# Two layers of attention and experts on one core: the second batch's gates, shared chunks and attention front moved to other places in the order of work

### Which function is being tuned?

```python
x = x + _L0_attn_ref(_layernorm(x), ...)  # latent attention, 8 heads
x = x + _L0_ffn_ref(_layernorm(x), ...)   # gates, 2 of 8 experts per token + a shared expert, width 352
x = x + _L1_attn_ref(_layernorm(x), ...)  # causal attention, 16 heads of 8, rotary
x = x + _L1_ffn_ref(_layernorm(x), ...)   # 2 of 8 experts chosen per batch

# _L0_ffn_ref
shared = _ffn(xf, shared_gate, shared_up, shared_down)
probs = softmax(xf @ gate_w.T);  topw, topi = top_k(probs, 2);  topw /= topw.sum(-1)
x_out = shared + sum_e _ffn(xf, expert_e) * weight_of_e
# _L1_attn_ref
q, k, v = split(x @ w_qkv);  q, k = rope(q), rope(k)
attn = softmax(where(causal, q @ k.T * scale, min));  out = (attn @ v) @ w_out
```

### What does the change do?

The gate logits of batch 2 are now followed at once by the first routed block. The ranks, slots, block experts and shares are computed by VectorE within blocks 0 to 7, and the scatter of batch 2 follows from there. Shared chunks 2 and 3 stand at the last block and behind it, between the staging of unit 0's stacks. Of the maxima only 36 pieces of unit 0 stand ahead of the first step; its other four, and all others, are woven into the steps, and the last four of each unit fall into its own first step. The rows of maxima are split and turned in two halves. The gather of batch 2 comes behind the staging of units 0 and 1. The fronts of chunks 2 and 3 lie within units 0 and 1: VectorE mixes and norms one or two operations at a piece, GpSimd does the norm's last product (second_xn) and the rotary (second_rope), TensorE turns and multiplies at steps 6 to 9. GpSimd also clears both key stacks, of which VectorE cleared one.

```diff
+MX1_FIRST = len(MX1) - HG
+MX1_HALF = MX1_FROM[0, 0]
+SPLIT1_STEP = (MX1_HALF + HG - 1) // HG
 NSTACK1 = 2 * (HG + 1)
 STACK1_KEYS = {0: (1, 1, 0), 1: (1, 1, 2), 4: (2, 0, 0), 5: (2, 0, 2)}
 
 
 
 
-FRONT_ADD, FRONT_RSTD, FRONT_XN, FRONT_TURN, FRONT_QKV, FRONT_ROPE = (31, 36), (32, 37), (33, 38), (34, 39), (35, 40), (39, 44)
-
-SECOND_ADD, SECOND_TURN, SECOND_QKV, SECOND_ROPE = (11, 21), (14, 25), (17, 28), (30, 39)
+FRONT_MIX, FRONT_STATS, FRONT_RSTD, FRONT_XN = ((33, 34), (39, 40)), (35, 41), (36, 42), (37, 43)
+FRONT_TURN, FRONT_QKV, FRONT_ROPE = (37, 43), (38, 44), (43, 46)
+
+FRONT_QKV_UNIT = {(6, 1): 0, (7, 1): 1, (8, 0): 2, (9, 1): 3}
+SECOND_FRONT = {2: (4, 2), 3: (20, 1)}
+RANKS_AT, COUNTS_AT, SLOTS_AT, EXPERTS_AT, SHARES_AT = (0, 1), 2, 4, 5, (6, 7)
 
 LAST_NORM_ORDER = (0, 2, 1, 3)
 NEWTON = 3
...
@@ -378,7 +387,18 @@
             h, c = i // QH, i % QH
             g = HP * ((c + pp) % 2) + h
             return slice(DC * g, DC * (g + 1))
-        XT_BANK, FRONT_BANK, ROUTE_BANKS, XNT1_BANKS, OUT_BANKS = 7, 6, (7, 6), (0, 1, 6, 7), (2, 2, 4, 5)
+        XT_BANK, ROUTE_BANKS, XNT1_BANKS, OUT_BANKS = 7, (7, 6), (0, 1, 6, 7), (2, 2, 4, 5)
+        DOWN_BANKS = (4, 5, 4, 4)
+        FRONT_BANKS = (6, 6, TURN1_BANK, TURN1_BANK)
+
+        def max1_bank(u, s):
+            return (MAX1_BANKS_FIRST if u == 0 and s < MX1_HALF else MAX1_BANKS)[s % 2]
+
+        def silu_pt(n):
+            return pt[:, 6 + n % 2 if n < 6 else n % 2, :]
+
+        def hidden_pt(n):
...
-                if b:
-                    pool.wait_ge(mix_add, NT)
                 for i in range(2):
                     pool.wait_ge(y_store[i], 16 * (b + 1) * NQ // 2)
-                for i in range(TS):
-                    for k in range(TOPK):
-                        nc.gpsimd.indirect_dma_start(
-                            gathered[:, i, k, :], None, ys[b],
-                            bass.IndirectOffsetOnAxis(ap=slot_i[:, b, k, i:i + 1], axis=0),
-                            ).then_inc(gathered_in[b * TS // TC + i // TC], 16)
+                for c in range(QH * b, QH * (b + 1)):
+                    if c == 1:
+                        pool.wait_ge(scattered[1], 16 * TOPK * TS)
+                    if c == 2:
+                        pool.wait_ge(mix_add, TC * TOPK)
+                    if c == 3:
+                        pool.wait_ge(eu_mm, 3 * NCH)
+                    for t in range(TC):
+                        for k in range(TOPK):
+                            i = c % QH * TC + t
+                            nc.gpsimd.indirect_dma_start(
+                                gathered[c][:, t, k, :], None, ys[b],
+                                bass.IndirectOffsetOnAxis(ap=slot_i[:, b, k, i:i + 1], axis=0),
+                                ).then_inc(gathered_in[c], 16)
...
+            def second_xn(c):
+                pool.wait_ge(norm_step, (c + 1) * N_NORM)
+                pool.wait_ge(norm_turn, c)
+                for t in range(TC):
+                    nc.gpsimd.tensor_scalar(xn[:, t, :], x[:, c * TC + t, :], mv[:, c % 2 * TC + t, 0:1],
+                                            norm[:, c % 2, 3, t:t + 1], ALU.subtract, ALU.mult).then_inc(norm_xn, 1)
...
+
             pool.wait_ge(consts, N_CONST)
             pool.wait_ge(xs_zero, 16 * B * (-(-NB * D // (TS * P))))
-            nc.gpsimd.memset(kstage[0][:, :, :, 3 * DH:3 * DH + 2].bitcast(F32), 1.0).then_inc(consts, 1)
-            pool.wait_ge(consts, N_CONST + 1)
-
+            nc.gpsimd.memset(kstage[0][:, :, :, 3 * DH:3 * DH + 2].bitcast(F32), 1.0).then_inc(stage_fixed, 1)
+            pool.wait_ge(x_turn, Q_ALL)
+            nc.gpsimd.memset(kstage[1][:].bitcast(F32), 0.0).then_inc(stage_fixed, 1)
+            pool.wait_ge(bu_mm, N_ALL)
+            nc.gpsimd.memset(qstage[1][:].bitcast(F32), 0.0).then_inc(stage_fixed, 1)
+            pool.wait_ge(stage_fixed, 3)
+            nc.gpsimd.memset(kstage[1][:, :, :, 3 * DH:3 * DH + 2].bitcast(F32), 1.0).then_inc(stage_fixed, 1)
+            nc.gpsimd.memset(key_stack1[0].bitcast(F32), 0.0).then_inc(keys_zero[0], 1)
+            nc.gpsimd.memset(key_stack1[1].bitcast(F32), 0.0).then_inc(keys_zero[1], 1)
+            pool.wait_ge(stage_fixed, 4)
+
+            pool.wait_ge(rope_step, 2 * (NCH // B) - 1)
+            stage_keys(0, 0)
             pool.wait_ge(rope_step, 2 * (NCH // B))
+            stage_queries(0, 0)
             pool.wait_ge(v_out, TS)
             pool.wait_ge(v_ones, 1)
-            stage_keys(0, 0)
-            stage_queries(0, 0)
             stage_values(0, 0)
-            gather(1)
-            pool.wait_ge(x_turn, Q_ALL)
-            pool.wait_ge(bu_mm, N_ALL)
-            nc.gpsimd.memset(key_stack1[1].bitcast(F32), 0.0).then_inc(keys_zero[1], 1)
-            nc.gpsimd.memset(kstage[1][:].bitcast(F32), 0.0).then_inc(consts, 1)
-            nc.gpsimd.memset(qstage[1][:].bitcast(F32), 0.0).then_inc(consts, 1)
-            pool.wait_ge(consts, N_CONST + 3)
-            nc.gpsimd.memset(kstage[1][:, :, :, 3 * DH:3 * DH + 2].bitcast(F32), 1.0).then_inc(consts, 1)
-            pool.wait_ge(consts, N_CONST + 4)
             stage_keys(1, 1)
             stage_queries(1, 1)
             stage_values(1, 1)
+            gather(1)
 
             for u in range(U1):
-                if u + 2 < U1:
-                    if u == 0:
-                        pool.wait_ge(rope_step, 2 * NCH)
-                        pool.wait_ge(v_out, NT)
+                if u + 2 < U1 and u != U1 // B - 2:
                     stage_keys(u + 2, u % 2)
                 for k in range(K1_FIRST):
                     mask(u, k)
+                    if u == U1 // B - 2 and k == 0:
+                        second_rope(3, 0)
+                if u == U1 // B - 2:
+                    stage_keys(u + 2, u % 2)
+                    second_rope(3, 1)
                 if u + 2 < U1:
                     stage_queries(u + 2, u % 2)
                 if u and u + 1 < U1:
...
+                if i == N_ALL - 1:
+                    shared_silu(2, [0])
                 block_h_T(i)
+                if i == N_ALL - 1:
+                    shared_silu(2, [1])
                 if i:
                     block_y(i - 1)
                 for c in range(NCH // B):
...
+                            max_rows1(u, pp, 1)
+                        if k == K1 - 1 and g == 0 and s:
+                            max_rows1(u + 1, 1 - pp, 0)
+                        if u < 2 and (k, g) == (6, 0):
+                            front_turned(2 + u)
+                        if u < 2 and (k, g) in FRONT_QKV_UNIT:
+                            front_qkv(2 + u, FRONT_QKV_UNIT[k, g])
                     if k == 0 and not first:
                         context1_T(u - 1, 1)
                     if k == K1_FIRST:
                         context1_T(u, 0)
 
+            front_qkv(1, 2)
+            shared_silu(2, [2])
+            front_qkv(1, 3)
+            shared_silu(3)
             act.wait_ge(keys_zero[0], 1)
             for n in range(2):
                 for r in range(HG):
                     stack_keys(0, 0, n, r)
                 stack_queries(0, 0, n)
-            for c in range(NCH // B, NCH):
-                front_turned(c)
-                for t in range(TC):
...
-            shared_up(2)
-            shared_down(2)
-            expert_counts(1)
-            shared_up(3)
-            shared_down(3)
 
 
...
                 if i == 0:
-                    pe.wait_ge(moe_add, NCH)
+                    pe.wait_ge(moe_add, B)
+                if i == N_ALL - 1:
+                    shared_up(2, [0])
                 block_h_turns(i)
+                if i == N_ALL - 1:
+                    shared_up(2, [1])
                 if i:
                     block_down(i - 1)
+                if i == COUNTS_AT:
+                    expert_counts(1)
                 for c in range(NCH // B):
                     if i == FRONT_TURN[c]:
                         if c == 0:
...
+            def second_front_at(u, k, end):
+                c = 2 + u
+                if u < 2 and (k, end) == (6, 0):
+                    pe.wait_ge(stacked, (u + 2) * NSTACK1 + HG)
+                    front_turn(c)
+                if u < 2 and (k, end) in FRONT_QKV_UNIT:
+                    t = FRONT_QKV_UNIT[k, end]
+                    if t == 1:
+                        pe.wait_ge(stacked, (u + 2) * NSTACK1 + (HG + 1))
+                    if t == 3:
+                        pe.wait_ge(m1_rows, u * 2 + 3)
+                    front_qkv(c, t)
+
             def unit1(u, pp, first=False, s=True, t=True):
                 def piece(k, r):
...
-                            scores_max1(u + 1, 1 - pp, n)
-                    elif t:
-                        scores_max1(u + 2, pp, n - len(MX1))
-
+                        scores_max1(u, pp, n)
+                    elif s:
+                        scores_max1(u + 1, 1 - pp, n - len(MX1))
+
+                front = u < 2
                 for k in range(K1):
```

(185 more changed lines are left out.)

208 lines of the change are left out of this document (111 added, 97 removed).

### What does the profiler show before the change?

The page is one execution under the profiler, slowest core; times in us unless marked ns, Lnnn a source line. Parts: engine busy times, 40 slices in busy tenths (PEclk is TensorE's granted clock), DMA queues, the critical chain, the costliest instruction groups (busy, mean ns, idle before and its releaser), DMA issues.

```text
span 973.9 us, 13788 instructions
## 1 busy us (share of the span) xinstructions
PE 820.4 (84%) x4634; PEld 481.5 (49%) x4634; DVE 609.0 (63%) x1551; ACT 517.1 (53%) x891; POOL 359.2 (37%) x395
## 2 busy tenths in 40 slices
PE   5899999999999887769967942579999999999858
PEld 2354344344444334549966831355555555554336
DVE  6957768667677356543314657967777777775061
ACT  3245566565565752215634620247767766776632
POOL 3425666567466558060050065021331331221100
PEclk9968999999999898899997965769999999999979
DMA  9300000000000001011221120000000000000001
GB/s 343 126 1 1 1 1 1 1 1 1 1 1 1 1 14 52 0 55 44 63 79 28 41 82 14 0 1 1 2 1 1 1 2 1 1 1 1 1 0 44
DMA packets 22494, 24.60 MB, mean 25 GB/s; under 512 B 3320, under 2 KB 19834, under 8 KB 22171
## 3 DMA queue, kind: packets, MB, share of 16 engines
q1 hardware_dynamic: 19752, 18.10, 5.7%
q0 software_dynamic: 2048, 4.20, 1.5%
q10 hardware_dynamic: 626, 1.43, 0.4%
HBM read 14.54 MB, written 9.18 MB: 24 GB/s over the span
## 4 chain that ended last, share of the span: by engine, by line
PE 59%; DVE 24%; ACT 5%; issue 4%; another core or an unknown queue 4%; POOL 3%; DMA 1%; ACTq 0%; SPq 0%; DVEq 0%; POOLq 0%
PE ps L1448 8%; PE ps L1486 6%; PE ps L1108 6%; PE ps L1116 5%; PE ps L1469 5%; DVE ps L2144 5%; PE ps L1083 5%; PE ps L1393 3%; PE ps L1124 3%; DVE mx_part L1737 2%; PE ps L1072 2%; ACT rounded L667 2%; DVE cT L1760 2%; ACT pt L724 2%
## 5 line engine op out<-in xcount | busy, mean ns | idle before, releaser
L1737 DVE TENSOR_REDUCE mx_part<-ps 128x1 f32<-128x512 f32 x256 | 163.4, 682 | 69.4 <-PE ps L1083 68.6
L724 ACT ACTIVATE pt<-ps 128x512 f32<-128x512 f32 x256 | 141.3, 596 | 86.7 <-PE ps L1108 78.8
L926 ACT ACTIVATE pt<-ps 128x1024 f32<-128x1024 f32 (+1 forms) x160 | 148.8, 938 | 65.8 <-PE ps L1469 64.3
L1448 PE MATMUL ps<-rounded 128*128 128x512 f32 (+3 forms) x384 | 141.5, 411 | 12.0 <-DVE mx L2144 4.3
L2144 DVE CUSTOM_DVE_ANT_0 ps<-ps,later 128x128 f32<-128x128 f32 (+3 forms) x256 | 119.5, 519 | 46.0 <-PE ps L1448 45.2
L667 ACT ACTIVATE rounded<-ps 32x512 fp32r<-32x512 f32 (+3 forms) x166 | 97.8, 591 | 80.3 <-PE ps L1072 20.7
L1108 PE MATMUL ps<-rounded 100*128 100x512 f32 x256 | 124.7, 500 | 13.5 <-ACT pt L724 12.6
L1469 PE MATMUL ps<-rounded 128*128 128x512 f32 (+3 forms) x384 | 124.2, 367 | 0.6 <-ACT pt L926 0.2
L619 POOL TENSOR_SCALAR_AFFINE_SELECT pt<-pt 128x512 f32<-128x512 f32 x64 | 39.8, 635 | 208.6 <-ACT pt L926 208.6
L1083 PE MATMUL ps<-rounded 98*128 98x512 f32 x256 | 105.3, 431 | 10.9 <-DVE rounded L1730 7.7
L1448 PEld LDWEIGHTS ps<-rounded 128*128 128x128 f32 x384 | 74.3, 203 | 50.4 <-DVE mx_part L2147 16.0
(11 more groups left out here) (269 smaller groups left out, 1260.1 us busy)
## 6 DMA issues: line engine op xcount, KB each, us to landing
wm<-in_wm SPq DMA_DIRECT2D x1, 4896.0 KB, 15.7
kstage<-to_experts SPq DMA_DIRECT2D x10, 256.0 KB
of_experts<-pt SPq DMA_DIRECT2D x10, 256.0 KB, 2.4
to_experts<-kstage SPq DMA_DIRECT2D x4, 512.0 KB, 4.1
wm<-in_experts SPq DMA_DIRECT2D x1, 1028.0 KB
x<-in_x SPq DMA_DIRECT2D x4, 256.0 KB, 5.9
out<-x SPq DMA_DIRECT2D x4, 256.0 KB, 2.3
to_experts<-kstage SPq DMA_DIRECT2D x2, 448.0 KB, 5.4
```

The costliest lines, as they stand in the source:

```text
L724: nc.scalar.activation(pt0(k, i), ps[:, ST0_BANKS[i % 2], :], ACT.Exp, scale=SCALE0).then_inc(exp_done, 1)
L926: nc.scalar.activation(pt[:, 4 * (t % 2) + 2 * g:4 * (t % 2) + 2 * g + 2, 0:w], ps[:, ST1_BANKS[2 * g]:ST1_BANKS[2 * g] + 2, 0:w], ACT.Exp ...
L1448: ins = mm(bank[:, o:o + w], query_stack1[pp][:, i * P:(i + 1) * P], key_stack1[pp][:, r, c * CH:c * CH + w], start=(o == 0), stop=(o == p ...
L1737: v.tensor_reduce(mx_part[u % 2][:, o:o + 1], ps[:, max_bank(u, n), :], AX_X, ALU.max).then_inc(max_done, 1)
```

### How fast was the old version?

| | before |
|---|---|
| median of 3 runs | 977.51 us (973.58 to 978.97) |
| the profiled execution | 975.9 us, its span 973.9 us |
| PE busy | 820.4 us (84%) |
| DVE busy | 609.0 us (63%) |
| ACT busy | 517.1 us (53%) |
| POOL busy | 359.2 us (37%) |
| score matmuls of the maxima, L1448, x384 | 141.5 us, 411 ns each |
| score matmuls of the units, L1469, x384 | 124.2 us |
| the last block's second product ends | at 562.8 us |
| unit 0's first score of the maxima (L1448) starts | at 576.1 us |
| unit 0's first transposed score (L1469) starts | at 645.6 us |

### What happened to the run time?

The edit saved 2.6% of the run time.

The changed kernel takes 950.86 us (948.32 to 953.76, four runs) beside 975.6 us of the kernel before on the same chip: a ratio of 0.9744, 95% interval 0.9700 to 0.9788. Built and run again with other kernels, it took 951.68 us beside 975.44 (ratio 0.9753, 0.9719 to 0.9787). The profiled execution shown here took 953.76 us, its span is 951.9 us; against the 973.9 us of before it shows 22.0 us of the gain.

What follows compares the result with a forecast made beforehand. Between gates and units the kernel was taken as bound by chains of short steps on several engines, not one engine's work. Sum: 977.5 - 45 + 20 = 952.5 us; predicted 952 us, 80% range 936 to 970.

Steps and rivals of the forecast that it cites:

- 45 us gained: Up to the first unit's scores: they should start near 600 us instead of 645.6.
- 20 us given back in the units: In the units: twelve more pieces, the fronts' turns and qkv, and VectorE work, together charged 20 us.
- The first blocks 31 us earlier: After batch 2's gate logits: the first routed blocks should start about 31 us earlier, near 409 us.
- The scatter of batch 2 charged with 10 us in the blocks: In the routed blocks: the 5.8 us stall and its neighbours at this scatter now fall there, about 10 us.
- Ranks and slots in the blocks: In the routed blocks: ranks and slots slip in for about 3 us.
- The blocks' end at 545 us: At the last routed block: the blocks should end near 545 us instead of 562.8.
- The 20 us from the blocks' end to the first maxima score: Behind the blocks: rotary, staging, clearing stacks and shared chunks 2 and 3, some 20 us; maxima start near 565 us.
- The maxima stretch at 35 us: Unit 0's maxima ahead of its scores: 36 of 40 pieces make 29 us, taken as 35 with the second gather.
- the 15 charged for their work on TensorE and VectorE: Fronts in the units: about 7 us of TensorE, and about 7 us of VectorE in each of units 0 and 1.
- the 5 us charged for twelve more pieces: In the units: they carry twelve more pieces of maxima, about 5 us.
- The way to the other side: Rotary delays masks, norm chains delay maxima, scatter stall doubles: about 998 us; slower by over 0.5% given 0.07.

### Why was the prediction right on the sum and wrong in its parts?

The kernel before waits on chains between its stages, and the change was forecast to bring it from 977.5 to 952 us: 45 us gained by the time unit 0's first transposed score starts, 20 us given back in the units. It took 950.86 us. The direction, the size and the place of the largest gain were right. Two terms were mis-sized and cancelled each other: by the first transposed score 32.7 us were gained, not 45 (645.6 to 612.9 us), and the units gave back 10.3 us, not 20 (273.5 to 283.8). That the sum came within 2 us of the time is therefore luck.

**The main cause.** The layer-norm fronts of batch 2's chunks stood between the pieces of unit 0's maxima. A front is a chain of small VectorE operations, and both VectorE and TensorE work in order: TensorE stood for 18.4 and 5.1 us at the turns of the two chunks' normed rows, until VectorE had done them, and the maxima behind waited too. The stretch from the first maxima score to the first transposed one was 69.5 us, with TensorE busy for 32.3. In the changed kernel, with the fronts inside units 0 and 1, it is 32.3 us. Putting only the fronts back ahead of the first step, all else as changed, made the stretch 55.4 us and the kernel 970.8 us against 951.7: 19 us of the 24 or 25. The other 14 us between 55.4 and 69.5 go with the rest of the change, such as the twelve pieces of maxima fewer, and they come back in other stages. Putting only the shared chunks and the routing back ahead of the blocks took 956.4 us: some 5 us, uncertain by 2 or 3. With both put back the kernel took 978.2 us beside 975.4 of the kernel before (ratio 1.002, 1.000 to 1.004). So the two parts make the whole gain, and the rest of the change taken together wins nothing. The two overlap little: the fronts' place is worth 19.1 us with the blocks first and 21.9 with the blocks late, the blocks' place 4.7 and 7.4.

**The first blocks 31 us earlier: too much.** The start was read from a chain entry at 439.9 us as the first turned hidden block. That was block 1; block 0's turn began at 433.6 us. The real lead at block 0's hidden product is 25.4 us (433.0 to 407.6). The forecast of the new start, near 409 us, was good. The same slip made the blocks 123 us long (439.9 to 562.8 us) where they were 129.8 (433.0 to 562.8).

**The scatter of batch 2 charged with 10 us in the blocks: too little, and the step that failed most.** The gap between two blocks is 15.6 us, and without the 16 indirect writes the 46 blocks take 125.3 us in place of 144.0 and the changed kernel 933.5 us, 17.4 less. In the old order the writes cost about 10 us already (965.5 us in one run, against 975.9), half of them in the wait for block 0 and half in the blocks. So the move made the scatter 7 us dearer, and after it the blocks' lead was 11 us. Ranks and slots in the blocks were charged with 3 us, and that was right: with the writes left out in both orders, block 9's hidden product comes 21.0 us after block 0's in the new order and 17.8 in the old one.

**The blocks' end at 545 us: 559.0.** To the 129.8 us of before the scatter adds 13.4 (18.7 in place of 5.3). Two more terms were left out of the sum. Chunk 1's norm stands at block 43, and block 45's hidden product waits behind its turn, 3.6 us of it a wait of TensorE for the normed rows: 6.8 us after that of block 44, in place of 2.6, which cut the lead to 7.7 us. And the last block's second product ends 7.4 us after its hidden one, in place of 3.5. Ranks and slots leave almost nothing by block 44, where the two orders without the writes are level (118.5 and 118.4 us after block 0). The 20 us from the blocks' end to the first maxima score were right (559.0 to 580.6). It starts at 580.6 us, later than before (576.1), where 565 was forecast: what the blocks had gained was spent on the scatter and on shared chunks that used to hide ahead of them. The chunks are not all loss behind the blocks, since the way from block 45 to the maxima grows by only 10.5 us over the kernel with them put back (29.0 against 18.5); this is why some 5 us remain.

**The maxima stretch at 35 us: right,** 32.3 us. VectorE is busy there for 23.7 us, less than the 29 of the sum, which added up the mean of each operation although neighbouring records overlap. The rest of the stretch is waiting, part of it while the second gather is issued.

**The units charged with 20 us: twice too much.** The fronts in the units cost 4.1 us (283.8 against 279.7 us without them), not the 15 charged for their work on TensorE and VectorE. VectorE had room: 190.5 us busy of 273.5 before, 212.2 of 283.8 after. The order of the maxima and what else is left cost 6 to 7 us (279.7 and 280.9 us with the fronts ahead, 273.5 in the kernel before), near the 5 us charged for twelve more pieces.

**The way to the other side,** a kernel slower than before at about 998 us, needed three things: GpSimd's rotary to hold up the masks, VectorE's norm chains to hold up the maxima of units 0 and 1, and the scatter's cost in the blocks to double. The last one nearly came, 18.7 us where 10 were charged. The first did not show: GpSimd is busy 87 of the units' 284 us, and the waits of the values' matmuls on masks are 1.5 us in the page of either kernel. Of the second there is at most the 4.1 us above.

What stays open: from the last gate logits to block 0's hidden product the kernel before waits 31.0 us, the changed one with the shared chunks put back ahead of the blocks 37.6, and the one with the fronts put back too 33.9. Taken to block 10's hidden product it is 56.2, 60.0 and 56.4 us. So with both put back nothing of it is left, and with the shared chunks alone 3.8 us are. They fall into the stretch in which the scatter runs, why was not tried, and they are in the 5 us that the blocks' place is worth there.

### To carry to other kernels

A chain of short dependent steps on an in-order engine costs what waits behind it: find the stage where that engine also empties the banks of the bottleneck, and deal the chain out one or two steps at a time in a stage that has room. A lead won early must be followed to the next point where everything meets; here 25 us at the first block were 11 after one scatter and below zero at the maxima. Before a batch of indirect writes is moved, look at what the engines do while it is issued, and price it by a run without it. Where the profile names no engine for the end of a wait, look when the semaphore it waits on was updated: here that named TensorE.

### What did the runs show of the hardware?

While GpSimd issues 16 indirect writes in 20 us, the other engines work in short bursts between waits whose end the profile puts down to no engine ("remote"): ScalarE waits so for 4.6, 3.1 and 5.9 us, VectorE once for 13.3. TensorE's granted clock is 0.72 over the 19 us that hold the gap, against 1.00 in the same 19 us without the writes. The DMA engines' mean busy share is 0.13 in those 19 us, lower than the 0.19 without the writes, so their bandwidth as a whole is not what runs out.

The kept trace also has the moment of every semaphore update, by which one engine tells another that it is done, and these moments tell what the waits were for. In most of the changed kernel TensorE's updates follow the recorded end of their matmul by 0.01 us. Here they do not (us from the span's start):

| TensorE's matmul | its recorded end | its update | what started then |
|---|---|---|---|
| L1448, the gate half of a block | 425.26 | 426.06 | ScalarE, 426.08 |
| L1448, the up half | 425.75 | 428.21 | VectorE's hidden product, 428.31 |
| L1456, turns | 426.07 | 431.08 | ScalarE, 431.10 |
| L1464, second product | 426.74 | 434.68 | ScalarE, 434.71 |
| L1448, the gate half | 427.23 | 438.89 | ScalarE, 438.92 |
| L1448, the up half | 427.71 | 443.79 | VectorE's hidden product, 443.89 |
| L1456, turns | 436.00 | 445.23 | ScalarE, 445.26 |

From 445.5 us on, 3 us after the last write was issued, the updates follow at once again. So the engines waited for TensorE's updates, which came up to 16 us late. The same stands in each trace kept here at each batch of 16 indirect transfers, scatter or gather (at batch 1's gather up to 15 us in either kernel), and nowhere between them; in the two kernels without the scatter of batch 2 no update is late at its place. The updates of ScalarE and VectorE are not late in this gap. The recorded ends of matmuls are modelled, so the trace does not tell whether the matmuls themselves ended late or only their updates, and what delays them no run shows.

The queues of the changed kernel between 415 and 450 us:

```profile
q1 hardware_dynamic: 2112, 1.05, 10.9%
q0 software_dynamic: 512, 1.05, 8.7%
q8 instruction: 2, 0.03, 0.4%
q14 instruction: 1, 0.01, 0.1%
```

Two queues of the kind "instruction" move three packets in this stretch, so the engines get instructions by DMA meanwhile. The Trainium skill, "Runtime: NRT & Kernel Launch", section "Instruction fetch mechanics", says that each sequencer fetches its instructions by a DMA queue of its own, block by block, and that crossing a block is mostly hidden. The trace does not disagree here: the packets took at most 1.14 us, the two within the gap's time landed at 426.2 and 437.2 us, where none of the long waits above ends, and without the writes the same two queues move three packets in the same stretch with TensorE never idle from 427 to 446 us.

The same scatter costs about 10 us in one order and 17.4 us in the other, so its price depends on what runs beside it.
